# Attention by groups of heads, with half of the keys and values and half of the output projection computed between its units

### What is the reference?

```python
q = (x @ Wq.T).reshape(b, s, 16, 128)
k = (x @ Wk.T).reshape(b, s, 4, 128)
v = (x @ Wv.T).reshape(b, s, 4, 128)
q, k = rope(q), rope(k)                       # each kv head serves 4 query heads
scores = einsum("bhqd,bhkd->bhqk", q, k) * 128 ** -0.5
scores = where(iq >= ik - 128, scores, -inf)
out = einsum("bhqk,bhkd->bhqd", softmax(scores), v) @ Wo.T
x = layernorm(x + out)
w_gu, w_down = dequant_fp4(gate_up), dequant_fp4(down)   # 8 nibbles an int32, a scale per 128
gate, up = split(x @ w_gu.T)                  # 2 x 5632
y = (silu(gate) * up) @ w_down.T
x = layernorm(x + y / sqrt(mean(y * y) + 1e-6))
```

### Which lines change?

Stage A computes all queries but only the keys and values of groups 0 and 1 (96 jobs, and 32 of the former 128 left out). The attention units run group by group, with the tiles in rising order in groups 0 and 2 and in falling order in groups 1 and 3, and a unit counts as long from 17 blocks of keys on (36 units with the DMA transpose, 32 before). Keys and values of groups 2 and 3 are computed in 32 jobs "J" of four parts each, spread over rows 0 to 107 of 256 in proportion to the units' lengths: x is loaded a second time in 16 halves of a span, TensorE multiplies into bank 7 (which the transposed probabilities used before in the long units), VectorE does the rotation or a copy, GpSimd adds and everything goes to DRAM, from where it replaces the keys and values of groups 0 and 1 as those end. The first query tiles are loaded once all queries are stored. The output projection between units is now the first half of the columns of 13 tiles (26 jobs "W"), all in group 3; the other 38 jobs run in stage C, tile by tile, with three buffers for the rows. The unpacking of 4-bit weights takes its sign from the same shift as the rest: four operations of 512 columns and two of 2048 stand in for eight of 512 and one of 2048, ahead of the multiplication by the scales.

```diff
...
-ORD = [13, 15, 14, 12, 11, 10, 9, 8, 7, 6, 5, 4, 3, 2, 1, 0]
+ORD = list(range(15, -1, -1))
 NBLK = [min(2 * i + 3, 32) for i in range(NT)]
 pi_d = np.array([4 * (p % 512) + p // 512 for p in range(D)])
 pi_j = np.array([4 * (p % 1408) + p // 1408 for p in range(II)])
-JOBS = []
-for _kind, _sp in [("KV", 0), ("KV", 1), ("Q", 0), ("Q", 1)] + [
-        (_k, _s) for _s in range(2, 8) for _k in ("KV", "Q")]:
-    if _kind == "Q":
-        JOBS += [("Q", _sp, _x) for _x in range(8)]
-    elif _sp == 0:
-        JOBS += [("K", 0, _x) for _x in range(4)] + [("V", 0, _x) for _x in range(4)]
-    else:
-        for _x in range(4):
-            JOBS += [("K", _sp, _x), ("V", _sp, _x)]
+def kv_jobs(sp):
+    return [("K", sp, 0), ("K", sp, 1), ("V", sp, 0), ("V", sp, 1)]
+JOBS = kv_jobs(0) + kv_jobs(1)
+for _c in range(4):
+    JOBS += [("Q", _s, 2 * _c + _x) for _s in range(2) for _x in range(2)]
+for _s in range(2, 8):
+    JOBS += kv_jobs(_s) + [("Q", _s, _x) for _x in range(8)]
...
-U_BLK = [NBLK[ORD[u // 4]] for u in range(NU)]
+U_TILE = [u % 16 if u // 16 % 2 == 0 else 15 - u % 16 for u in range(NU)]
+U_BLK = [NBLK[i] for i in U_TILE]
+LONG = [n >= 17 for n in U_BLK]
...
-T_BANK = [(4, 5, 7)[g % 3] if g < PAIR0[32] else 4 + g % 2 for g in range(NPAIR)]
+T_BANK = [(4, 5, 7)[g % 3] if 32 <= PAIR_UNIT[g] < 48 else 4 + g % 2 for g in range(NPAIR)]
...
+NJB = 32
+_cost = [0.0]
+for _s in range(128):
+    _cost.append(_cost[-1] + U_BLK[_s // 4] + 1.5)
+J_SLOT = [0, 1, 2, 3]
+for _p in range(4, 4 * NJB):
+    _at = _cost[4] + (_cost[108] - _cost[4]) * (_p - 4) / (4 * NJB - 4)
+    J_SLOT.append(max(_s for _s in range(128) if _cost[_s] <= _at))
+NPRE = 13
+WQ = [(k, (0, 1)) for k in range(NPRE)] + [(k, (2, 3)) for k in range(NPRE)]
+WQ += [(k, (0, 1, 2, 3)) for k in range(NPRE, NT)]
+WJ = [(q, k, dg) for q, (k, dgs) in enumerate(WQ) for dg in dgs]
+NPW = 2 * NPRE
+WQ_FIRST = [min(n for n, w in enumerate(WJ) if w[0] == q) for q in range(len(WQ))]
+WQ_LAST = [max(n for n, w in enumerate(WJ) if w[0] == q) for q in range(len(WQ))]
+W_SLOT = []
+for _k in range(NPRE):
+    _b = 4 * (48 + _k) + (15 if _k < 8 else 17)
+    W_SLOT += [_b + _p // 2 for _p in range(8)]
...
+    f = [("J", x) for x in range(4 * NJB) if J_SLOT[x] == _s]
+    f += [("W", x) for x in range(4 * NPW) if W_SLOT[x] == _s]
     m = sorted([((i + 0.45) / len(q), e) for i, e in enumerate(q)]
                + [((i + 0.5) / len(p), e) for i, e in enumerate(p)]
-               + [((i + 0.6) / W_SLOT.count(_s), ("W", W_SLOT.index(_s) + i))
-                  for i in range(W_SLOT.count(_s))], key=lambda z: z[0])
+               + [((i + 0.6) / len(f), e) for i, e in enumerate(f)], key=lambda z: z[0])
...
+            def kv_part(e):
+                n, part = divmod(e, 4)
+                h, is_v = divmod(n, 2)
+                if part == 0:
+                    if n == 0:
+                        te.wait_ge(dWb, 32)
+                    if not is_v:
+                        te.wait_ge(dXb[h % 2], 16 * (h // 2 + 1))
+                    if n >= 1:
+                        te.wait_ge(vJe, n)
+                a, c0 = divmod(part, 2)
+                out = bank(7)[:, 256 * a:256 * a + 256]
+                for c in range(8 * c0, 8 * c0 + 8):
+                    if is_v:
+                        ins = te.matmul(out, xb[h % 2][:, c, a:a + 255:2], wvb[:, c, :],
+                                        start=(c == 0), stop=(c == 15))
+                    else:
+                        ins = te.matmul(out, wkb[:, c, 128 * a:128 * a + 128],
+                                        xb[h % 2][:, c, :], start=(c == 0), stop=(c == 15))
+                if part == 3:
+                    ins.then_inc(tJb, 1)
...
+            def proj_part(n, part):
+                q, k, dg = WJ[n]
+                if part == 0:
+                    if n == WQ_FIRST[q]:
+                        te.wait_ge(dOr[q % 4], 16 * (q // 4 + 1))
+                    if n < NPW:
+                        if n >= 1:
+                            te.wait_ge(vWe, n)
+                    elif n >= NPW + 4:
+                        te.wait_ge(vWe, n - 3)
+                    if n == 0:
+                        te.wait_ge(dWo, 16 * NH)
+                    if n == NPW:
+                        te.wait_ge(dWp, 16 * NH)
+                        te.wait_ge(vWe, NPW)
+                for h in range(4 * part, 4 * part + 4):
+                    ins = te.matmul(bank(w_bank(n)), On[q % 4][:, h, :],
+                                    wo[dg // 2][h][:, 512 * (dg % 2):512 * (dg % 2) + 512],
+                                    start=(h == 0), stop=(h == NH - 1))
+                if part == 3:
+                    ins.then_inc(tW, 1)
...
+                            te.wait_ge(dQt[u % 4], 32 * (u // 4 + 1))
+                            if 32 <= u < 48:
+                                te.wait_ge(dKV2, 32 * ((U_BLK[u] + 7) // 8))
+                            if u == 48:
+                                te.wait_ge(dKV3, 32)
...
+            te.wait_ge(vS, CH0[NROW])
+            n = NPW
+            for k in range(NT):
+                if k == 1:
+                    te.wait_ge(aO, NU)
+                while n < len(WJ) and WJ[n][1] == k:
+                    for part in range(4):
+                        proj_part(n, part)
+                    n += 1
+                if k >= 2:
+                    x2_transposes(k - 2)
...
+            def kv_evac(n):
+                h, is_v = divmod(n, 2)
+                v.wait_ge(tJb, n + 1)
+                if is_v:
+                    if h >= 2:
+                        v.wait_ge(dVs[h % 2], 16 * (h // 2))
+                    v.tensor_copy(vst[h % 2][:].rearrange("p g b d -> p b g d"),
+                                  bank(7).rearrange("p (b g d) -> p b g d", b=2, g=2)
+                                  ).then_inc(vJe, 1)
+                    return
+                v.wait_ge(dTb[h % 2], 16 * (h // 2 + 1))
+                if h >= 1:
+                    v.wait_ge(gK, h)
+                src = bank(7).rearrange("p (g q) -> p g q", g=2)
+                cos = tabb[h % 2][:, 0, :].unsqueeze(1).broadcast_to([128, 2, 256])
+                sin = tabb[h % 2][:, 1, :].unsqueeze(1).broadcast_to([128, 2, 256])
+                tmp = t1[:].rearrange("p (g q) -> p g q", g=2)
+                own = t2[:].rearrange("p (g q) -> p g q", g=2)
+                v.tensor_tensor(tmp[0:64], src[64:128], sin[0:64], ALU.mult)
+                v.tensor_tensor(tmp[64:128], src[0:64], sin[64:128], ALU.mult)
+                v.tensor_tensor(own, src, cos, ALU.mult).then_inc(vJe, 1)
...
+                if t == 2:
+                    v.wait_ge(tW, len(WJ))
                 words = X[t % 4][:, 0:512]
                 scales = X[t % 4][:, 512:1024].bitcast(F16)
                 d = dec[t % 5]
                 for n in range(4):
                     if n < 3:
-                        v.tensor_scalar(d[:, n, :], words, 9 - 4 * n, 0x0E00,
+                        v.tensor_scalar(d[:, n, :], words, 9 - 4 * n, 0x1E00,
                                         ALU.logical_shift_left, ALU.bitwise_and)
                     else:
-                        v.tensor_scalar(d[:, n, :], words, 3, 0x0E00,
-                                        ALU.logical_shift_right, ALU.bitwise_and)
-                for n in range(4):
-                    ins = v.tensor_scalar(sgn[:, n, :], words, 12 - 4 * n, 0x8000,
-                                          ALU.logical_shift_left, ALU.bitwise_and)
+                        ins = v.tensor_scalar(d[:, n, :], words, 3, 0x1E00,
+                                              ALU.logical_shift_right, ALU.bitwise_and)
                 ins.then_inc(vB, 1)
                 v.wait_ge(vB, t + 1)
-                v.tensor_tensor(d[:], d[:], sgn[:], ALU.bitwise_or).then_inc(vOr, 1)
+                v.tensor_scalar(d[:], d[:], 28672.0, None, ALU.add).then_inc(vCy, 1)
+                v.wait_ge(vCy, t + 1)
+                v.tensor_scalar(d[:], d[:], 0x8E00, None, ALU.bitwise_and).then_inc(vOr, 1)
                 v.wait_ge(vOr, t + 1)
...
+            n = NPW
+            for k in range(NT):
+                if k < NPRE:
+                    v.wait_ge(dRl[k % 3], 16 * (k // 3 + 1))
+                    stats(k, 0)
+                    stats(k, 1)
+                if k == 0:
+                    v.wait_ge(tQK, CH0[NROW])
+                    v.wait_ge(aE, NROW)
+                if k >= 3:
+                    v.wait_ge(dX2[k % 3], 16 * (k // 3))
+                    v.wait_ge(aXb, k - 2)
+                first = n
+                while n < len(WJ) and WJ[n][1] == k:
+                    dg = WJ[n][2]
+                    v.wait_ge(tW, n + 1)
+                    v.wait_ge(dXw[n % 4], 16 * (n // 4 + 1))
+                    v.tensor_tensor(x2_row(k)[:, 512 * dg:512 * dg + 512], bank(w_bank(n)),
+                                    xw[n % 4][:], ALU.add).then_inc(vWe, 1)
+                    if n > first:
```

(158 more changed lines are left out.)

558 lines of the change are left out of this document (265 added, 293 removed).

### Where does the old version spend its time?

How to read it: one execution, slowest core, us unless ns; L and a number is a source line. 1 busy time by engine, 2 the same in 40 slices (tenths; PEclk the granted TensorE clock), 3 DMA queues, 4 the chain that set the end, 5 groups by cost and what they waited for, 6 DMA issues and landing times.

```text
span 3564.2 us, 54769 instructions; the slowest of 8 cores (3548.1 to 3564.2 us)
## 1 busy us (share of the span) xinstructions
PE 3335.0 (94%) x18286; PEld 1771.1 (50%) x18612; DVE 2520.2 (71%) x5543; ACT 1149.7 (32%) x1792; POOL 120.2 (3%) x106
## 2 busy tenths in 40 slices
PE   6999988898888999878999999999999999999996
PEld 2766655555555555434444444444444444444442
DVE  2665589888888776548666676666677777766667
ACT  0000049999998766534100000000012121100103
POOL 0000000000001011100000000000000000000000
PEclk9999989999999999989999999999999999999998
DMA  9633223433434754578111111231122222211114
GB/s 168 116 69 61 49 52 65 73 70 67 78 72 83 146 106 115 119 216 281 54 39 37 41 37 39 58 90 60 63 83 98 86 98 86 74 51 36 62 39 165
DMA packets 267633, 303.43 MB, mean 85 GB/s; under 512 B 180064, under 2 KB 190432, under 8 KB 257504
## 3 DMA queue, kind: packets, MB, share of 16 engines
q1 hardware_dynamic: 259488, 262.16, 27.3%
q0 software_dynamic: 7872, 37.75, 6.9%
HBM read 238.13 MB, written 71.43 MB: 87 GB/s over the span
## 4 chain that ended last, share of the span: by engine, by line
PE 79%; DMA 6%; issue 6%; DVE 5%; ACT 3%; SPq 0%; DVEq 0%; POOL 0%; ACTq 0%; POOLq 0%
PE ps L551 34%; PE ps L566 16%; PE ps L394 6%; PE ps L421 5%; PE ps L487 4%; PE ps L447 4%; PE ps L389 3%; PE ps L383 3%; DMA rd<-rr 3%; PE ps L463 2%; DVE Sbig L813 1%; DMA x2d<-r 1%; ACT PTs L646 1%; PE ps L490 1%; ACT Pbig L615 1%
## 5 line engine op out<-in xcount | busy, mean ns | idle before, releaser
L551 PE MATMUL ps<-x2T,dec 128*128 128x512 bf16 x5519 | 1213.8, 380 | 17.9 <-ACT x2T L667 8.9
L551 PEld LDWEIGHTS ps<-x2T,dec 128*128 128x128 bf16 x5632 | 551.9, 98 | 679.0 <-issue 17.3
L566 PE MATMUL ps<-dec,hT 128*128 128x512 bf16 x2603 | 573.7, 379 | 11.7 <-DVE hT L997 3.2
L813 DVE TENSOR_SCALAR_CACHE_REDUCE Sbig<-ps 128x1024 f32<-128x1024 f32 (+3 forms) x464 | 500.4, 1106 | 64.2 <-PE ps L421 24.5
L566 PEld LDWEIGHTS ps<-dec,hT 128*128 128x128 bf16 x2656 | 259.3, 98 | 326.1 <-issue 18.2
L720 ACT ACTIVATE sil<-ps 128x512 f32<-128x512 f32 x176 | 95.6, 594 | 967.6 <-PE ps L551 960.7
L421 PE MATMUL ps<-K,Qt 128*128 128x512 bf16 (+2 forms) x1179 | 359.2, 367 | 33.0 <-DVE Sbig L813 21.7
L487 PE MATMUL ps<-PTs,V 128*128 128x384 bf16 (+3 forms) x1190 | 344.1, 349 | 48.8 <-ACT Oraw L635 27.5
L869 DVE TENSOR_SCALAR dec<-X 128x512 uint16<-128x512 uint16 x792 | 183.4, 288 | 276.5 <-PE ps L566 173.6
L879 DVE TENSOR_TENSOR dec<-dec,sgn 128x2048 uint16<-128x2048 uint16 x264 | 323.5, 1225 | 28.4 <-DVE sgn L875 0.9
L881 DVE TENSOR_TENSOR dec<-dec,X 128x2048 bf16<-128x2048 f16 x264 | 323.5, 1225 | 27.5
(11 more groups left out here) (103 smaller groups left out, 2880.1 us busy)
## 6 DMA issues: line engine op xcount, KB each, us to landing
X<-units_in SPq DMA_DIRECT2D x264, 256.0 KB, 2.6
Rsb<-rd SPq DMA_DIRECT2D x64, 256.0 KB, 4.8
xs<-x_in POOLq DMA_DIRECT2D x7, 2048.0 KB, 19.2
x2d<-r SPq DMA_DIRECT2D x12, 1024.0 KB, 7.7
wq<-wq_in POOLq DMA_DIRECT2D x4, 2048.0 KB, 81.9
qd<-Qst SPq DMA_DIRECT2D x64, 128.0 KB, 2.3
Qt<-qd SPq DMA_DIRECT2D x16, 512.0 KB, 7.4
ond<-Ost SPq DMA_DIRECT2D x16, 512.0 KB, 6.9
```

The source lines that it names most:

```text
L551: ins = te.matmul(bank(4 * (m % 2) + 2 * up + half), wt[:, n, 128 * b:128 * b + 128], x2T[:, 4 * n + b, 512 * half:512 * half + 512], star ...
L566: ins = te.matmul(bank(tt), hT[:, 11 * n + b, 128 * tt:128 * tt + 128], wt[:, n, :], start=(b == 0 and n == 0), stop=(b == 10 and n == 3))
L813: v.tensor_scalar(S_row(s)[:, 1024 * e:1024 * e + wid], sbuf2(n)[:, :wid], -SCALE, None, ALU.mult, ALU.min, accum_out=mm[:, s % 4, e:e + 1 ...
```

### How long did it take before?

| | before |
|---|---|
| time, median of 3 runs | 3569.03 us (3560.97 to 3598.12) |
| the profiled execution: its time, and the span of its slowest core | 3565.59 us, 3564.2 us |
| TensorE (PE) busy | 3335.0 us, 94% |
| VectorE (DVE) busy | 2520.2 us, 71% |
| ScalarE (ACT) busy | 1149.7 us, 32% |
| GpSimd (POOL) busy | 120.2 us, 3% |
| chain of waits by engine | PE 79%, DMA 6%, issue 6%, DVE 5%, ACT 3% |
| stage A | 0 to about 477 us |
| attention | about 483 to 1550 us |
| stage C | about 1550 to 1687 us |
| stage D | about 1687 us to the end |

### What was predicted before the run?

TensorE was taken to bound stage A, with three engines nearly level in long attention units. Terms -110 + 50 + 8 + 5 - 5 = -52 us gave 3517 us, between 3470 and 3572 us.

### What happened to the run time?

New time over old: 1.0303, so slower.

The kernel after the change took 3711.32 us in the median of 4 runs (3655.22 to 4092.21), the kernel before 3565.41 us on the same chip (3560.97 to 3598.12). The ratio of the times is 1.0303, with a 95% interval of 1.0212 to 1.0394, and rests on two executions of the new kernel, 3655.22 and 3704.58 us. The first of them was profiled, with spans of 3617.2 to 3653.7 us on the eight cores. In some executions of every kernel here, the one before among them, the cores of one die ran at a lower granted clock (down to 0.81) and finished later (up to some 550 us); all ratios, and the single times given for the experiments, leave these out, and two experiments have so few others that there is no ratio.

What follows compares the result with a forecast made beforehand.

Steps and rivals of the forecast that it cites:

- Stage A, forecast -110 us and +8 us for the wait for the queries: Stage A loses 32 jobs of 3.45 us, -110 us; the first query tile waits for the last query's store and a reload, +8 us.
- TensorE has 9% to spare in the long units, and the moved jobs fill it: Attention: about 160 us of filler, 55 before, meets 9% slack of some 750 us in longer units; +50 us.
- A short unit takes about 10 us, as the round trip of the reciprocals stands 8.51 us in the chain: Attention, tiles 0 to 3: units with less filler get no shorter than the reciprocals' round trip, so they give back little.
- Stage C, forecast +5 us: Stage C: 6 more jobs, +21 us, mostly offset by three row buffers and first jobs under attention's end; +5 us.
- Stage D, forecast -5 us: Stage D: unpacking gets cheaper for VectorE, but matmuls wait only 17.9 us; -5 us.
- The strongest way to the other side: Groups 0, 1, 3: jobs don't pack, 860 us not 780; stage C pays 21 us; near 3620 us; slower by over 1%: 0.11.

### Why was the prediction wrong?

The forecast was 3517 us, 52 us less than before; the kernel became 3% slower.

**The main cause.** The change loads finished tiles of attention output 29 times where there were 16 loads, the first 13 of them soon after the store of the same tile, and puts the projection jobs that need those into the last group of heads, down to its shortest units. With all but four of these loads taken away, and every matmul left in place, the ratio fell from 1.0303 to 1.0094: 2.1 of 3.0 points, or 75 us by the ratios (35 to 115 by their intervals) and 48 us between the two profiled executions. The forecast had no term for these loads. In the last group the jobs stood in TensorE's order before their tile had landed: 34.5 us of TensorE waits on the slowest core; without the loads the group took 312 us and not 332, in the mean of the cores. In stage C TensorE waited 36.7 us for tiles; without the loads the stage took 152 us and not 185.

**Stage A, forecast -110 us and +8 us for the wait for the queries, measured -89 us.** Right in kind. The 32 jobs left, 5 us went to the wait for the last query, and some 9 us were lost at 100 to 150 us of the span, where TensorE was busy 41.35 of 50 us: the stores of queries, which only two buffers feed, stood in the chain for 8 to 10 us each, once for 28 us. In the kernel before TensorE was busy 49.95 of the same 50 us.

**"TensorE has 9% to spare in the long units, and the moved jobs fill it", attention +50 us: the wrong model.** Attention became 151 us longer on core 0. Of that the tile loads are a part only: without them it was still 98 us longer than before on core 6 (1145 us and 1047), twice the forecast. Three engines were nearly level (91, 88 and 87 of 100 us), and the sum counted only TensorE. It doesn't come out of its own terms either: 105 us more of filler less 9% of 750 us is 38 us if the 55 us of filler before had cost their full time, and 93 us if they had been hidden. With seven in eight of the moved matmuls for keys and values taken out again, 98 us of TensorE work, the kernel got 24 us faster, and attention was still 76 us longer than before. So more of TensorE's work hid than forecast, and still long units with such jobs took 26 to 28 us against 23 without. The jobs also bring 44 us of VectorE work, their stores and casting loads of x into a stage where VectorE is 79% busy in the first group and 93% in long units without jobs, and the change reorders the units. How the 76 us divide among these is open.

**"A short unit takes about 10 us, as the round trip of the reciprocals stands 8.51 us in the chain": the wrong reading of a row.** That store took 4.5 us in the median of the kernel before (1.4 to 27.9); 8.51 us was nearly twice that. By themselves the shortest units took 5 to 7 us at the end of group 1, less than forecast. With two projection jobs each, some 7 us of TensorE work, and the waits for tiles they took about 20 us in group 3, and 13 to 24 us on the same core with the tile loads taken away. Two of them, of 9 and 11 blocks, took 15 and 19 us in group 2 beside the loads of 8 MB of weights, cast to 4 MB on the way, and of keys and values. On another core they took 13 and 21 us with these loads beside them and 10 and 12 with the loads begun later, when the unit that had them instead took 38 us and not 17. The forecast took a duration under load for a fixed one, said that these units "get no shorter", and set nothing against their getting longer.

**Transposes beside loads of x: no term.** On the slowest core three of 36 DMA transposes landed after 20 to 34 us and not 8. Without the second loads of x none took over 15.5 us on any core, and groups 0 and 1 took 572 us and not 602 on that core. The kernel didn't get faster by it: groups 2 and 3 gave the time back.

**Stage C, forecast +5 us, measured +29 us.** The reasoning was that three row buffers take the store of the normalised rows (8.97 us in the chain) off the path. The store still stood in the chain, at 9 to 11 us for nine tiles running, but taking the wait for it out of SyncE's order changed nothing measurable: 1.0276 (1.0203 to 1.0349). What the forecast left out are the tile loads: without them the stage took 152 us on core 0, 4 us less than in the kernel before. That it was their bytes that counted (45.00 MB in the stage, 36.61 MB without them, at 243 and 241 GB/s) fits and isn't shown, as TensorE's waits for the tiles went with them.

**Stage D, forecast -5 us, measured -2 us.** Right in that little was to be won: VectorE is busy 1154 us in the stage and not 1310, and the stage's length hardly moved, as TensorE is busy 1832 of its 1876 us.

**The strongest way to the other side** was named as jobs that don't pack, near 3620 us. The direction came true, and in part the reason: attention stayed 98 us longer without the tile loads. But the larger part of the slowdown was the tile loads, which that way didn't name, and the moved matmuls were a small part (24 us). With tile loads, second loads of x and the order in stage C all eased at once the kernel was still about 22 us slower than before, in the one run compared.

Stage A had TensorE at 99.68 of 100 us and the long units had it at 87.16, beside ScalarE at 91.06, so the two stages differ little on TensorE, and the trace before showed it. The Trainium skill, in "Perfetto Trace Analysis", section "Optimization Strategy", says that interleaving may help when the most-contended engine changes over the course of a kernel. In this kernel TensorE is among the busiest in both stages, so the condition is hardly met, and the trace agrees in so far as nothing was gained.

### What carries over to other kernels?

When work moves between stages, write the sum for every resource that it uses, the bytes per stage among them, and not only for the engine that does the bulk: here 98 us of moved matmuls cost 24 us, and 25 loads of 512 KB, which the sum didn't have, cost 48 to 75 us. A consumer that stands in an in-order queue soon behind the store and reload of its input needs the distance of a whole store and load, measured under the traffic of that place. A DMA time read from the trace belongs to its surroundings: the same 2 KB store took from 1.4 to 27.9 us within one kernel, so take its median and its spread in the stage meant, and not one row.

### What was unexpected about the hardware?

- A DMA transpose and a casting load of 1 MB issued within 0.4 us of each other took 33.7 and 31.6 us; apart they took 8.5 and 9.3 us. Together that is nearly twice the time of one after the other, with a few smaller loads more in the first stretch.
- Removing 14 loads of 1 MB per core and 98 us of matmuls (in two separate runs) bought 0 and 24 us. With the loads of x gone all eight cores passed groups 0 and 1 within 5 us of each other, and the other two groups together became 38 to 61 us longer; the reason is open.
- TensorE's granted clock in group 3 was 0.95 with waits for tiles and 0.99 without them, on core 6, and its busy time fell from 288 to 279 us for the same matmuls. With 98 us of matmuls taken out of groups 0 and 1 the clock there was 0.95 and not 0.99, on the same core, and TensorE's busy time fell by 73 us only.
